# Attention scores as stacked bfloat16 products: maxima three half sequences ahead, operands and shifts filled in by transfers

## The chip, the cores and the metric

The program runs on one core of a Trainium2 chip. The metric is the device time of one execution in microseconds (us). Before the change it is 1230.39 us, the median of 3 runs (1228.69 to 1231.05).

## The reference, cut to what matters

The input is 16 sequences of 256 rows of 128 numbers, float32. Three layers follow one another; every sequence goes through them alone:

```python
x = x + 0.5 * ffn(layernorm(x))       # job m = 0..7
x = x + dilated_attention(layernorm(x))
x = x + 0.5 * ffn(layernorm(x))       # job m = 8..15

def ffn(x):                            # 16 heads of 8 features, 8 experts, top 2, hidden 512
    q, k, v = split(x @ w_qkv)
    scores = where(causal, q k^T / sqrt(8), min)
    o = softmax(scores) v @ w_o
    h = layernorm(x + o) * g1 + b1
    w = top2(softmax(h @ wg)), normalised
    moe = sum_e w_e * (gelu(h @ w1[e] + bb1[e]) @ w2[e] + bb2[e])
    return layernorm(h + moe) * g2 + b2
```

## The kernel before, in words

**Tiling.** Two sequences make a job (512 rows, 4 tiles of 128); there are 16 jobs, since each ffn layer has 8. Two jobs make a set; the chosen rows of a set are sorted by expert into 23 tiles of 128 rows (128 of them scattered and gathered by indirect transfers on the POOL queue), and each tile runs through one expert (`first`, `second`), three tiles in a batch, 8 batches.

**The order of work** is written out by hand in `make_order`. Time is cut in halves: a half is half of a sequence's attention, 64 halves with exponentials in all. A half has 17 slots, and each slot holds pieces of work; every engine walks through the same list, and issues its own part of each piece in that order. In each half stand two `scores` and two `exps` groups (a group is 4 of the 16 heads), two `weigh` groups, the `first` and `second` steps of three tiles, and in the slots `misc_1` to `misc_3` everything else of the jobs. Of the tile work, `first_c`, `turn_tiles` and `second_a` stand between the first `scores` and the first `exps` of a half.

**Scores and exponentials.** `scores(n, j)` of sequence n computes the scores of 4 heads with rows on partitions (L409, L413), adds the causal mask by a bfloat16 matmul (L417), and VectorE takes the row maxima (L748). They are needed only as a shift: after the 4 groups of a sequence the maxima are turned by TensorE (`shift`, L427) and VectorE adds them to the queries as extra rows (`q4s`, L765). `exps(n, j)` then computes the same scores again, transposed and with the shift (L439, L443); ScalarE takes the exponentials (L618), POOL masks them (L972), and `weigh` multiplies them by the values (L456, L460). Both kinds of group go through the same four PSUM banks `ps_quad`, in two pairs: a pair is filled by PE, emptied by VectorE (scores) or ScalarE (exps), and then filled again. So scores and exps alternate. `scores` runs 2 halves ahead of `exps`. The other pieces use a ring of 4 PSUM banks.

**Operands.** Each head has 8 features, which stand on 8 partitions of a strip of 32; four heads (i = 0..3) fill the four strips of the array. The matmuls are float32, each of which shows as two records of MATMUL and LDWEIGHTS. To get from the projection (features of all heads on 128 partitions) to the strips, ScalarE copies the keys (L608) and VectorE the queries (L733) out of PSUM, and `spread` on the SP queue writes the 256 KB to DRAM (L316), waits there until it has landed (L325), and reads it back by four transfers of 64 KB (L328) into `q4` or `k4`. For job m this happens in half 4m-4 (keys in `second_c`, queries in `end`), and the first scores of the job stand in half 4m-2.

**SP's queue** carries, in order, also the experts' weights (L351, 578 KB for each tile, 6 buffers; each load waits at L350 until the tile six before it is done), the sorted rows of a batch (L338) and the stores of tile outputs (L358).

**At the start** VectorE clears `values` and `q4` (L936, L938) and fills `k4` with -1 rows (L951); PE waits for these, and for the small inputs, before its first piece. After job 1's `spread`, SP packs the experts' weights (`pack`).

Of the kernel before, what the change touches and what calls it, by code (L numbers as in the profile page):

```python
# [25 lines left out]
SLOT = 32  # L26

# [11 lines left out]
KEPT = 6  # L39
# [13 lines left out]
def make_order():  # L53
# [37 lines left out]
    for s in range(SETS):  # L91
# [17 lines left out]
        for c in range(2):  # L109
# [9 lines left out]
            else:  # L119
# [7 lines left out]
                put(half + 1, "end", ("long_values", m, 1))  # L127
    return [p for half in range(FIRST_HALF, LAST_HALF + 1) for slot in SLOTS for p in at[half, slot]]
# [10 lines left out]
def build(nc, x, w_qkv, w_o, g1, b1, wg, w1, bb1, w2, bb2, g2, b2, out):  # L139
    x_tiles = x.rearrange("(c q) (h p) d -> c p (q h) d", q=2, p=P)  # L140
    out_tiles = out.rearrange("(c q) (h p) d -> c p (q h) d", q=2, p=P)
    parts = nc.dram_tensor("query_key_parts", [2, 2, P, TOK], F32, kind="Internal").ap()
# [5 lines left out]
    with ExitStack() as ctx:  # L148
# [9 lines left out]
        wqkv, wo, wgate = sb("wqkv", [P, 3 * D]), sb("wo", [P, D]), sb("wgate", [P, E])  # L158
        bb1_rows, bb1_t = sb("bb1_rows", [E * FC, P]), sb("bb1_t", [P, E * FC])
        g1_row, b1_row = sb("g1_row", [P, D]), sb("b1_row", [P, D])  # L160
        g2_row, b2_row = sb("g2_row", [P, D]), sb("b2_row", [P, D])
# [3 lines left out]
        row_of = sb("row_of", [P, SLOT])  # L165
# [3 lines left out]
        zeros = sb("zeros", [P, D])  # L169
# [4 lines left out]
        qk = sb("qk", [P, 2, TOK])  # L174
        q4, k4 = sb("q4", [P, 2, GROUPS, TOK]), sb("k4", [P, 2, GROUPS, TOK])
        q4s = sb("q4s", [P, 2, GROUPS, S])
# [3 lines left out]
        shift_cols = sb("shift_cols", [P, 2, 4, SLOT])  # L180
# [23 lines left out]
        weights = sb("weights", [P, WEIGHTS, ROW])  # L204
        act = sb("act", [P, ACTS, FC, P])
# [11 lines left out]

        small_in, x_in = sem("small_in"), sems("x_in", CHUNKS)
        const_dve, const_pool = sem("const_dve"), sem("const_pool")
        bias_turned, bias_ready, packed_in = sem("bias_turned"), sem("bias_ready"), sem("packed_in")  # L220
        zeroed = sem("zeroed")

        ring_full, ring_free = sem("ring_full"), sems("ring_free", RING)
# [44 lines left out]
        def tile_no(s, t):  # L268
            return TILES * s + t
# [831 lines left out]
```

## Time and profile before

| | |
|---|---|
| median of 3 runs | 1230.39 us |
| the profiled execution: its time | 1229.69 us |
| the profiled execution: its span, first to last instruction | 1227.9 us |
| busy share of the span | PE 86%, PE weight loads 69%, DVE 55%, ACT 52%, POOL 46% |
| mean granted TensorE clock | 0.935 of 2.4 GHz |
| DMA | 181 MB, 147 GB/s |

How to read it: PE is TensorE's matmuls, PEld its weight loads, DVE is VectorE, ACT ScalarE, POOL GpSimd, SP the queue that issues transfers. A matmul's record includes its way through the array, so that records of matmuls that follow one another overlap; what a matmul takes from the stream is the distance from its start to the next one's. Three stages can be told apart: only attention (to about 215 us), attention beside the experts (to about 1020 us), and the last experts alone.

### The profile page before, as it was taken

Reading aid. Unit: us, or ns where it says so; the run is one execution under the profiler, and the core shown is the slowest. Engines: PE = TensorE matmul, PEld = TensorE weight load, DVE = VectorE, ACT = ScalarE, POOL = GpSimd, SP = SyncE. Lnnn points to the kernel's source line nnn. Section 1 sums busy time; section 2 is a strip of 40 time slices with the busy share of each in tenths; the row PEclk is TensorE's granted clock in tenths of the full one; section 3 lists DMA queues with packets and bytes.
Section 4 is the critical chain, followed back from the end, with each engine's and each line's share of the span. In section 5 each row is a group of like instructions: output and inputs, shape, how many; then the busy total and the mean of one; then the engine's idle time right before and its main releaser. Section 6 shows DMA issues by size and latency. Waiting matters only on the chain. (4 is left out here: it accounts for less than half of the span.)

```text
span 1227.9 us, 29447 instructions
## 1 busy us (share of the span) xinstructions
PE 1055.9 (86%) x11041; PEld 851.3 (69%) x11041; DVE 671.8 (55%) x2097; ACT 640.2 (52%) x1377; POOL 567.9 (46%) x708
## 2 busy tenths in 40 slices
PE   1689898899999999999999999999999998777660
PEld 0456565678777777878788777878787787676560
DVE  4435656555556773666556763676556654340413
ACT  1034233366666666656566656666566667453230
POOL 1022335513554636554655636454655556544415
PEclk9589888899999999999999999999999999898795
DMA  4077010536474535564464635564464655677651
GB/s 112 9 157 165 4 35 32 175 113 192 144 205 131 169 112 159 163 181 140 116 201 131 170 124 141 159 190 143 134 184 139 193 164 173 199 244 247 196 206 43
DMA packets 116467, 180.98 MB, mean 147 GB/s; under 512 B 12360, under 2 KB 79464, under 8 KB 116328
## 3 DMA queue, kind: packets, MB, share of 16 engines
q1 hardware_dynamic: 108136, 162.32, 45.6%
q0 software_dynamic: 8192, 16.79, 4.4%
q8 instruction: 89, 1.46, 0.5%
q14 instruction: 50, 0.41, 0.1%
HBM read 145.10 MB, written 38.68 MB: 150 GB/s over the span
## 5 line engine op out<-in xcount | busy, mean ns | idle before, releaser
L748 DVE TENSOR_REDUCE part_max<-ps_quad 128x6 f32<-128x768 f32 x256 | 233.1, 952 | 161.0 <-PE ps_quad L417 161.0
L618 ACT ACTIVATE probs<-ps_quad 128x768 f32<-128x768 f32 x256 | 196.1, 809 | 214.1 <-PE ps_quad L443 213.7
L654 ACT ACTIVATE act<-ps_ring,weights 128x128 f32<-128x128 f32 x736 | 204.0, 378 | 110.7 <-PE ps_ring L537 110.0
L972 POOL TENSOR_SCALAR_AFFINE_SELECT probs<-probs 128x512 f32<-128x512 f32 x256 | 161.6, 644 | 214.7 <-ACT probs L618 210.9
L537 PE MATMUL ps_ring<-tile_t,weights 128*128 128x128 f32 x1472 | 207.4, 289 | 22.0 <-DVE tile_y L877 14.9
L537 PEld LDWEIGHTS ps_ring<-tile_t,weights 128*128 128x128 f32 x1472 | 187.2, 201 | 38.7 <-issue 30.6
L546 PE MATMUL ps_ring<-weights,act 128*128 128x128 f32 x1472 | 202.0, 284 | 10.2 <-DVE tile_y L877 6.3
L546 PEld LDWEIGHTS ps_ring<-weights,act 128*128 128x128 f32 x1472 | 182.2, 196 | 27.7 <-issue 17.0
L977 POOL TENSOR_TENSOR rstd<-var_eps,power 128x4 f32<-128x4 f32 x56 | 57.9, 1033 | 267.3 <-DVE var_eps L704 267.3
L1030 POOL DMA_INDIRECT picked<-sorted_outputs,place x128 | 123.4, 964 | 76.4 <-issue 76.3
L1017 POOL DMA_INDIRECT sorted_rows<-h_rows,place x128 | 124.3, 971 | 52.8 <-issue 34.1
L409 PE MATMUL ps_quad<-k,q 32*128 32x256 f32 x1024 | 126.4, 455 | 25.3 <-DMA q<-query_key_parts 19.5
L877 DVE TENSOR_TENSOR tile_y<-ps_ring,weights 128x128 f32<-128x128 f32 x184 | 52.5, 286 | 141.6 <-PE ps_ring L546 141.2
L443 PE MATMUL ps_quad<-q4s,k 32*128 32x256 f32 x1024 | 115.6, 387 | 0.0
L439 PE MATMUL ps_quad<-q4s,k 32*128 32x128 f32 x1024 | 95.4, 329 | 18.2 <-DVE part_max L748 18.2
L439 PEld LDWEIGHTS ps_quad<-q4s,k 32*128 32x128 f32 x1024 | 60.0, 188 | 53.4 <-DVE part_max L748 26.9
L409 PEld LDWEIGHTS ps_quad<-k,q 32*128 32x128 f32 x1024 | 57.3, 196 | 50.5 <-DMA q<-query_key_parts 22.0
L456 PE MATMUL ps_ring<-probs,values 128*32 128x256 f32 x1024 | 84.2, 401 | 4.1 <-POOL probs L972 3.6
L417 PE MATMUL ps_quad<-causal,ident_bf 128*128 128x256 bf16 x512 | 83.9, 290 | 0.0
L413 PEld LDWEIGHTS ps_quad<-k,q 32*128 32x128 f32 x1024 | 74.7, 200 | 5.1
L654 ACT ACT_TABLE_LOAD x51 | 65.4, 1283 | 23.3 <-PE ps_ring L537 21.7
L413 PE MATMUL ps_quad<-k,q 32*128 32x128 f32 x1024 | 72.5, 284 | 0.0
(130 smaller groups left out, 1355.8 us busy)
## 6 DMA issues: line engine op xcount, KB each, us to landing
weights<-expert_weights SPq DMA_DIRECT2D x184, 578.0 KB, 5.0
tile_rows<-sorted_rows SPq DMA_DIRECT2D x56, 192.0 KB, 5.3
sorted_outputs<-tile_y SPq DMA_DIRECT2D x56, 192.0 KB
query_key_parts<-qk SPq DMA_DIRECT2D x32, 256.0 KB, 3.6
k<-query_key_parts SPq DMA_DIRECT2D x64, 64.0 KB
q<-query_key_parts SPq DMA_DIRECT2D x64, 64.0 KB
sorted_rows<-zeros SPq DMA_DIRECT2D x2, 1472.0 KB, 10.6
xs<-in_L_attn_x SPq DMA_DIRECT2D x8, 256.0 KB, 6.1
```

Source lines behind the costliest of these rows:

```text
L409: pe.matmul(ps_quad[:, i, 0:S], q4[rows, par, j, at + P:at + S], k4[rows, par, j, at:at + S], start=True, stop=True, tile_position=(32 * i ...
L413: pe.matmul(ps_quad[:, i, S:3 * P], q4[rows, par, j, at:at + P], k4[rows, par, j, at:at + P], start=False, stop=True, tile_position=(32 * ...
L439: pe.matmul(ps_quad[:, i, 0:P], k4[rows, par, j, at + P:at + S], q4s[rows, n % 2, j, P:S], start=True, stop=True, tile_position=(32 * i, 0))
L443: mm = pe.matmul(ps_quad[:, i, P:3 * P], k4[rows, par, j, at:at + P], q4s[rows, n % 2, j, :], start=True, stop=True, tile_position=(32 * i ...
L537: mm = pe.matmul(bank(use)[:, f * P:(f + 1) * P], weights[:, k % WEIGHTS, f * P:(f + 1) * P], tile_t[:, n % 2, t % BATCH, :], start=True, ...
L546: mm = pe.matmul(bank(use)[:, 0:D], act[:, k % ACTS, f, :], weights[:, k % WEIGHTS, F + f * D:F + (f + 1) * D], start=(f == 0), stop=(f == ...
L618: sc.activation(probs[:, r % PROBS, 2 * a:2 * a + 2, :], ps_quad[:, 2 * a:2 * a + 2, 0:3 * P], ACT.Exp, scale=HD ** -0.5).then_inc(pair_fr ...
L654: ins = sc.activation(act[:, k % ACTS, f, :], bank(use)[:, f * P:(f + 1) * P], ACT.Gelu_apprx_tanh, bias=weights[:, k % WEIGHTS, 2 * F + f ...
L748: dve.tensor_reduce(part_max[:, :, heads, j].rearrange("p c i -> p i c"), ps_quad[:, heads, 0:3 * P].rearrange("p i (c k) -> p i c k", c=3 ...
L972: pool.affine_select(out=both, in_=both, compare_op=ALU.is_ge, fill=0.0, base=0, pattern=[[0, 2], [0, 2], [1, P]], channel_multiplier=-1). ...
L1017: pool.indirect_dma_start(sorted_h[s % 2][:, :], bass.IndirectOffsetOnAxis(place[:, s % 2, n * SET_TT + t:n * SET_TT + t + 1], 0), h_rows[ ...
L1030: pool.indirect_dma_start(picked[:, m % 2, n, tt, :], None, sorted_y[s % 2][:, :], bass.IndirectOffsetOnAxis(place[:, s % 2, n * SET_TT + ...
```

## The change

**Three bfloat16 parts.** A projection is no longer copied as float32. ScalarE writes its bfloat16 rounding (`project`), VectorE subtracts that from the projection (`rest`), ScalarE rounds the rest (`middle`), VectorE subtracts again (`low`). So query and key are each a sum of three bfloat16 numbers. A strip now has 64 partitions: 48 hold 6 products of parts (8 features each), 16 hold the shifts in two parts. Two strips, so two heads at a time, fill the array; a matmul of a head is one bfloat16 pass with 48 or 64 rows in the place of a float32 one with 32 rows. Number and widths of the matmuls per head stay. The mask matmul stays.

**Transfers.** `spread` is split in `spread_out` (two transfers of 192 KB each for queries and for keys, runs of 1 KB) and, some slots later, `spread_in` (six transfers, 768 KB for each of the two, rows of 8 KB). The shifts no longer go through VectorE: ScalarE copies them out of PSUM, and `shift_in` (two transfers) writes them to the strips of the queries.

**Order.** `scores` is 3 halves ahead; `norm` to `project` are up to one half earlier, and for job m `spread_out` and `spread_in` stand in half 4m-4 (`first_c`; `misc_1` for keys, `weigh_last` for queries), with the job's first scores in half 4m-3. `shift` moves from `misc_3` of half 2n-1 to `weigh_0` of half 2n-2.

**Start.** `values` is cleared on POOL, `q4` isn't cleared any more, the second half of the keys' -1 rows and the constants move to `keys_rest` (half -5), the bias transpose to `bias` (half -4); VectorE reorders `w_qkv` for queries and keys.

```diff
@@ make_order
-            put(half - 2, "scores_0", ("scores", n, j))
-            put(half - 2, "scores_1", ("scores", n, j + 1))
+            put(half - 3, "scores_0", ("scores", n, j))
+            put(half - 3, "scores_1", ("scores", n, j + 1))
-        put(2 * n - 1, "misc_3", ("shift", n))
+        put(2 * n - 2, "weigh_0", ("shift", n))
+        put(2 * n - 2, "first_b", ("shift_in", n))
-        put(first - 5, "misc_2", ("norm", m))
-        put(first - 5, "misc_3", ("norm_apply", m))
-        put(first - 4, "misc_1", ("turn", m))
-        put(first - 4, "misc_2", ("project", m, 1))
-        put(first - 4, "second_c", ("spread", m, 1))
-        put(first - 4, "misc_3", ("project", m, 0))
-        put(first - 4, "end", ("spread", m, 0))
+        put(first - 5, "scores_0", ("norm", m))
+        put(first - 5, "misc_1", ("norm_apply", m))
+        put(first - 5, "misc_2", ("turn", m))
+        put(first - 5, "second_c", ("project", m, 1))
+        put(first - 5, "weigh_0", ("rest", m, 1), ("project", m, 0))
+        put(first - 5, "misc_3", ("middle", m, 1))
+        put(first - 5, "first_b", ("rest", m, 0))
+        put(first - 5, "end", ("middle", m, 0))
+        put(first - 4, "scores_0", ("low", m, 1), ("low", m, 0))
+        put(first - 4, "first_c", ("spread_out", m, 1), ("spread_out", m, 0))
+        put(first - 4, "misc_1", ("spread_in", m, 1))
+        put(first - 4, "weigh_last", ("spread_in", m, 0))
@@ sync
+            def spread_out(m, which):
+                sp.wait_ge(split_ready[which], m + 1)
+                for i in range(STRIPS):
+                    sp.dma_start(parts[m % 2, which, i].rearrange("n d j t -> (d j) n t"),
+                                 qk[STRIP * i:STRIP * (i + 1), which, :, :]).then_inc(parts_out[which], 16)
+
+            def spread_in(m, which):
+                into = (q_stack, k_stack)[which]
                 if m >= 2:
+                    pair_used(sp, ("exps", 2 * m - 3, GROUPS - 1), 1)
+                elif which:
+                    sp.wait_ge(keys_set, m + 1)
+                sp.wait_ge(parts_out[which], 16 * STRIPS * (m + 1))
+                for i in range(STRIPS):
+                    for place_of_run, count in RUNS[which]:
+                        at = STRIP * i + HD * place_of_run
+                        sp.dma_start(into[at:at + HD * count, m % 2, :, :].rearrange("p j t -> p (j t)"),
+                                     parts[m % 2, which, i, 0:count].rearrange("n d j t -> (n d) (j t)")
+                                     ).then_inc(parts_in[which][m % 2], 16)
+
+            def shift_in(n):
+                freed(sp, ("shift", n))
+                if n >= 4:
+                    pair_used(sp, ("exps", n - 4, GROUPS - 1), 1)
+                for i in range(STRIPS):
+                    rows = slice(STRIP * i + STACK, STRIP * (i + 1))
+                    sp.dma_start(q_stack[rows, n // 2 % 2, :, n % 2 * S:n % 2 * S + S],
+                                 shift_rows[rows, n % 2, :].unsqueeze(1).broadcast_to([STRIP - STACK, PAIRS, S])
+                                 ).then_inc(shifted[n % 2], 16)
@@ tensor, scores (exps alike, with 64 rows)
-                    for i in (2 * a, 2 * a + 1):
-                        rows = slice(32 * i, 32 * i + SLOT)
-                        pe.matmul(ps_quad[:, i, 0:S], q4[rows, par, j, at + P:at + S], k4[rows, par, j, at:at + S],
-                                  start=True, stop=True, tile_position=(32 * i, 0))
+                    q, k = q_stack[:, par, 2 * j + a, at:at + S], k_stack[:, par, 2 * j + a, at:at + S]
+                    for i in range(STRIPS):
+                        rows = slice(STRIP * i, STRIP * i + STACK)
+                        pe.matmul(ps_quad[:, 2 * a + i, 0:S], q[rows, P:S], k[rows, :], start=True, stop=True,
+                                  tile_position=(STRIP * i, 0))
@@ scalar
+                sc.activation(qk[:, which, 0, :], bank(("project", m, which)), ACT.Copy).then_inc(split_hi[which], 1)
...
+                sc.activation(qk[:, which, 1, :], rest[:, which, :], ACT.Copy).then_inc(split_mid[which], 1)
...
+                sc.activation(shift_rows[:, n % 2, :], bank(use)[:, 0:S], ACT.Copy).then_inc(free_sem(use), 1)
@@ vector, scores, once a sequence
-                    dve.tensor_tensor(shift_cols[:, 1, :, 0:GROUPS], part_max[:, 0, :, :], part_max[:, 1, :, :],
-                                      ALU.max)
-                    dve.tensor_copy(shift_cols[:, 0, :, 0:GROUPS], part_max[:, 2, :, :]).then_inc(shift_ready, 1)
+                    dve.tensor_tensor(row_max[:, 1, :, :], part_max[:, 0, :, :], part_max[:, 1, :, :], ALU.max)
+                    step(dve.tensor_copy(row_max[:, 0, :, :], part_max[:, 2, :, :]))
+                    settle()
+                    step(dve.tensor_copy(max_hi[:, :, :, :], row_max[:, :, :, :]))
+                    settle()
+                    for qt in range(2):
...
+                        dve.tensor_copy(cols[:, :, :, :, 0], high)
+                        ins = dve.tensor_tensor(cols[:, :, :, :, 1], row_max[:, qt, :, :].rearrange(
...
-            def shift(n):
...
-                dve.tensor_tensor(q4s[:, n % 2, :, :], q4[:, n // 2 % 2, :, n % 2 * S:n % 2 * S + S],
-                                  bank(use)[:, 0:S].unsqueeze(1).broadcast_to([P, GROUPS, S]), ALU.add
-                                  ).then_inc(free_sem(use), 1)
+                dve.tensor_tensor(rest[:, which, :], bank(("project", m, which)), qk[:, which, 0, :], ALU.subtract
...
+                dve.tensor_tensor(qk[:, which, 2, :], rest[:, which, :], qk[:, which, 1, :], ALU.subtract
```

## Rows read from the trace of the kernel before

**Rows 1.** The page: busy time of each engine, and the granted clock in 40 slices.
```profile
PE 1055.9 (86%) x11041; PEld 851.3 (69%) x11041; DVE 671.8 (55%) x2097; ACT 640.2 (52%) x1377; POOL 567.9 (46%) x708
...
PEclk9589888899999999999999999999999999898795
```
**Rows 2.** Busy time in the three stages (window: length, engines, clock, DMA share, GB/s).
```profile
37.00:215.40 178.40, 154.75 (x1604) 104.67 (x1601) 100.65 (x249) 55.49 (x89) 57.48 (x74) 0.85 0.30 68
215.40:1020.40 805.00, 766.49 (x8346) 624.96 (x8344) 490.21 (x1539) 503.57 (x1048) 415.55 (x480) 0.99 0.53 157
1020.40:1228.00 207.60, 127.92 (x1075) 118.31 (x1073) 66.98 (x278) 77.94 (x234) 90.33 (x93) 0.83 0.59 188
```
**Rows 3.** The same by halves: two of the eight from 491.7 us, and their sum.
```profile
537.60:557.40 19.80, 17.55 (x178) 14.45 (x175) 14.68 (x49) 10.80 (x23) 9.45 (x12) 0.91 0.64 169
...
575.80:595.40 19.60, 17.13 (x191) 14.17 (x188) 15.98 (x71) 10.86 (x23) 7.41 (x9) 0.93 0.23 69
...
sum 138.80, PE 132.52 PEld 108.50 DVE 86.21 ACT 85.39 POOL 73.56; mean PE 16.57 PEld 13.56 DVE 10.78 ACT 10.67 POOL 9.20
```
**Rows 4.** PE in order of time, 614 to 624 us (start, length, line).
```profile
614.84 0.73 PE L409 MATMUL ps_quad<-k,q 32*128 32x256 f32 x8
...
615.72 0.61 PE L417 MATMUL ps_quad<-causal,ident_bf 128*128 128x256 bf16 x4
616.16 1.06 PE L537 MATMUL ps_ring<-tile_t,weights 128*128 128x128 f32 x8
...
618.70 0.52 PE L439 MATMUL ps_quad<-q4s,k 32*128 32x128 f32 x8
...
619.58 0.64 PE L456 MATMUL ps_ring<-probs,values 128*32 128x256 f32 x8
...
621.87 0.70 PE L409 MATMUL ps_quad<-k,q 32*128 32x256 f32 x4 [0.34 <-ACT probs L618]
...
623.87 1.06 PE L490 MATMUL ps_ring<-wo,attn_feat 128*128 128x128 f32 x8
```
**Rows 5.** Groups by line: count, then busy us and mean ns, then idle before.
```profile
L748 DVE TENSOR_REDUCE part_max<-ps_quad 128x6 f32<-128x768 f32 x256 | 233.1, 952 | 161.0 <-PE ps_quad L417 161.0
L618 ACT ACTIVATE probs<-ps_quad 128x768 f32<-128x768 f32 x256 | 196.1, 809 | 214.1 <-PE ps_quad L443 213.7
...
L409 PE MATMUL ps_quad<-k,q 32*128 32x256 f32 x1024 | 126.4, 455 | 25.3 <-DMA q<-query_key_parts 19.5 <-ACT probs L618 4.6 <-DVE part_max L748 1.2
...
L765 DVE TENSOR_TENSOR q4s<-q,ps_ring 128x1024 f32<-128x1024 f32 x32 | 39.1, 1221 | 31.5 <-PE ps_ring L427 29.4 <-DVE tile_y L877 2.1
...
L733 DVE COPY qk<-ps_ring 128x512 f32<-128x512 f32 x16 | 11.1, 692 | 43.3 <-PE ps_ring L387 43.3
...
L608 ACT ACTIVATE qk<-ps_ring 128x512 f32<-128x512 f32 x16 | 9.6, 597 | 50.4 <-PE ps_ring L387 50.4
...
L758 DVE COPY shift_cols<-part_max 128x16 f32<-128x16 f32 x32 | 6.5, 202 | 0.0
```
**Rows 6.** SP's issues around one job's queries (517 to 548 us).
```profile
536.74 0.37 SPq L351 DMA_DIRECT2D weights<-expert_weights  x1
537.15 0.43 SPq L316 DMA_DIRECT2D query_key_parts<-qk  x1
542.57 1.33 SPq L328 DMA_DIRECT2D q<-query_key_parts  x4
```
**Rows 7.** The start, in order of time.
```profile
6.27 3.47 DVE L938 MEMSET q<- 128x4096 f32 x1 [0.80 <-issue]
...
35.37 1.25 PE L409 MATMUL ps_quad<-k,q 32*128 32x256 f32 x8 [12.55 <-DMA q<-query_key_parts]
```
**Rows 8.** PE from 549 us, and the clock of 3.2 us behind it.
```profile
549.74 0.49 PE L439 MATMUL ps_quad<-q4s,k 32*128 32x128 f32 x4 [1.92 <-DVE part_max L748]
...
551.46 0.79 PE L456 MATMUL ps_ring<-probs,values 128*32 128x256 f32 x8
...
552.00:555.20 3.20, 3.20 (x24) 2.81 (x17) 2.08 (x13) 1.21 (x3) 1.16 (x2) 0.50 0.02 6
```

More of the change, by code:

```diff
@@ L26 @@
 SLOT = 32
+STRIPS = 2
+STRIP = 64
+PAIRS = HEADS // STRIPS
+PRODUCTS = 6
+RUNS = (((0, 2), (2, 3), (5, 1)), ((0, 3), (3, 1), (4, 2)))
+STACK = HD * PRODUCTS
+KEPT = 6
 JOBS = 2 * CHUNKS
@@ L309, in pack @@
                     sp.dma_start(sorted_h[i].rearrange("(t p) d -> p t d", p=P),
[L310 to L329 removed]
+                                 zeros.unsqueeze(1).broadcast_to([P, TILES, D])).then_inc(zeroed, 16)
@@ L386, in project @@
                 take(pe, use)
-                pe.matmul(bank(use), wqkv[:, which * D:(which + 1) * D], xn_t[:, :], start=True, stop=True
+                pe.matmul(bank(use), w_qk[:, which, :], xn_t[:, :], start=True, stop=True
                           ).then_inc(ring_full, 1)
@@ L451, in weigh @@
                     freed(pe, ("values", n // 2))
+                if j == 0 and n == 0:
+                    pe.wait_ge(values_set, 1)
                 pe.wait_ge(selected, 2 * EXP_NO["exps", n, j] + 2)
@@ L617, in exps, with shift @@
                     pair_used(sc, ("exps", n, j), a)
-                    sc.activation(probs[:, r % PROBS, 2 * a:2 * a + 2, :], ps_quad[:, 2 * a:2 * a + 2, 0:3 * P], ACT.Exp,
+                    sc.activation(probs[:, r % PROBS, 2 * a:2 * a + 2, :], ps_quad[:, 2 * a:2 * a +
+                    2, 0:3 * P], ACT.Exp,
                                   scale=HD ** -0.5).then_inc(pair_free[a], 1)
+            def shift(n):
+                use = ("shift", n)
+                if n >= 2:
+                    sc.wait_ge(shifted[n % 2], 16 * STRIPS * (n // 2))
+                full(sc, use)
+                sc.activation(shift_rows[:, n % 2, :], bank(use)[:, 0:S], ACT.Copy).then_inc(free_sem(use), 1)
             def weigh(n, j):
@@ L934, in long_values, with keys_rest @@
                 ins.then_inc(free_sem(use), 1)
-            step(dve.memset(values[:, :, :, :, :], 0.0))
+            def keys_rest():
+                for j in range(PAIRS):
+                    ins = dve.tensor_scalar(k_stack[:, 1, j, :], pair_rows[:, j:j + 1].broadcast_to([P, TOK]), -1.0,
+                                            None, ALU.mult)
+                ins.then_inc(keys_set, 1)
+                dve.memset(long_xn[:, :, D:D + 1], float(RATE))
+                dve.memset(chosen_bf[:, :, SET_TT, :], 0.0)
+                dve.tensor_copy(ident_bf[:, :], ident[:, :])
+                dve.tensor_reduce(phase_of[:, :], ident[:, :].rearrange("p (m r) -> p r m", r=RATE), AX.X, ALU.add
+                                  ).then_inc(bf_ready, 1)
@@ L953, in _ @@
-            ins.then_inc(const_dve, 1)
-            pieces = {"norm": norm, "norm_apply": norm_apply, "project": project, "values": project_values,
-                      "scores": scores, "shift": shift, "rows": rows, "attn_out": attn_out, "mid_norm": mid_norm,
+            step(dve.tensor_reduce(pair_rows[:, :], row_of[:, STACK:STRIP].rearrange("p (j c) -> p j c", c=2), AX.X,
+                                   ALU.add))
+            settle()
+            for j in range(PAIRS):
+                ins = dve.tensor_scalar(k_stack[:, 0, j, :], pair_rows[:, j:j + 1].broadcast_to([P, TOK]), -1.0, None,
+                                        ALU.mult)
@@ new lines, in _ @@
+            ins.then_inc(keys_set, 1)
+            dve.wait_ge(w_in, 16)
+            for which in range(2):
+                ins = dve.tensor_copy(w_qk[:, which, :].rearrange("p (i d j) -> p i d j", i=STRIPS, d=HD),
+                                      w_given[:, which * D:(which + 1) * D].rearrange("p (j i d) -> p i d j", j=PAIRS,
+                                                                                      i=STRIPS))
+            ins.then_inc(weights_turned, 1)
+            pieces = {"keys_rest": keys_rest, "norm": norm, "norm_apply": norm_apply, "rest": rest_of, "low": low,
+                      "values": project_values,
+                      "scores": scores, "rows": rows, "attn_out": attn_out, "mid_norm": mid_norm,
```

192 lines of the change are left out of this document (93 added, 99 removed).

## The prediction

> **What bounds the kernel now.** I read the page first: TensorE is busy for 86% of the span, VectorE for 55%, ScalarE for 52% [rows 1]. A mean over stages says little, so the windows by stage come next. The reader is to see that there are three kernels in one [rows 2]. Up to 215 us there is only attention, PE is busy 155 of 178 us at a granted clock of 0.85. From 215 to 1020 us the experts run beside attention: PE is busy 766 of 805 us (95%) at 0.99, which is the 2.4 GHz level nearly all the time. Behind 1020 us the change touches nothing. So 805 of the 1228 us are bound by PE. The windows by half [rows 3] show how even that is: eight halves take 138.8 us, PE fills 132.5, DVE 86.2, ACT 85.4. But in two halves of the eight DVE is busy 14.7 of 19.8 and 16.0 of 19.6 us, and there PE idles and the clock falls to 0.91 and 0.93.
>
> PE in order of time [rows 4] gives what one group of 4 heads takes from the stream, start to start. Scores that aren't interrupted: 614.84 to 616.16, 1.32 us, of which the mask is 0.44 (615.72 to 616.16). Scores where the second pair of banks comes late: 621.87 to 623.87, 2.00 us. Exps: 618.70 to 619.58, 0.88 us; interrupted ones 549.74 to 551.46, 1.72 us [rows 8]. In the view whole groups are the more frequent, and I take 1.6 us for scores and 1.1 us for exps, 2.7 us together. There are 1024/8 = 128 such groups of each [rows 5], two of each in a half.
>
> **Matmuls: the gain.** Of a whole scores group 0.88 us are float32 matmuls, 4 heads side by side. The only bfloat16 price in the trace is the mask's: 256 columns over the whole array every 0.44/4 = 0.11 us [rows 4]. At that rate, a pair of 64-row strips side by side should cost 0.11 for 256 columns and half of it, 0.055, for 128; two pairs make 0.33 us. About 0.10 us goes to the first weight load. So scores become 0.33 + 0.10 + 0.44 = 0.87 us, exps 0.43, together 1.3. The bound from above is that two strips don't run side by side: 0.66 in place of 0.33, twice, so 1.96 us. I take 1.3, because the four strips of today plainly overlap (8 records of 455 ns mean in a row of 0.73 us [rows 4, 5]). That takes 1.4 us a group and 2.8 us a half off PE; over the 805/16.8 = 48 halves of the middle stage 134 us.
>
> **What of it is given back.** The waits don't shrink with the matmuls. Each group is followed by two reduces of 0.95 us or two exponentials of 0.81 us [rows 5], which free or fill the same banks; the cover on PE between them (an expert tile's step is 8 records at 0.11 us, 0.9 us) stays as it is, and where a half has only that much between `scores` and `exps`, the second pair now waits 0.3 us longer, because the first pair's matmuls no longer hide so much of the second reduce. That is up to 0.6 us a half. In the two halves of eight with 14.7 and 16.0 us of DVE, DVE becomes the bound: PE would need 17.1 - 2.8 = 14.3, DVE 16.0. I give back 0.9 us a half in all and keep 1.9, x 48 = 91 us. In the first stage PE is less full; there a group's cycle is scores, two reduces, exps, exponentials, and what leaves that cycle is the part of the matmuls not under a reduce, some 1.1 us a group, 2.2 a half. Of its 15 halves some 12 have that form: 26 us, of which I take 17, for the transfers below.
>
> **VectorE.** Removed: the shift's add, 32 x 1.22 = 39 us, and 16 query copies, 11 us. Added: 64 subtractions of 512 columns, by the copy's 0.69 us [rows 5] 44 us, as long as their two bfloat16 operands bring nothing (half of it if they do), and five more small operations a sequence of about 0.2 us, 32 us with their waits. Net +26 us at most, 0.4 us a half, in the mean 10.8 of then about 15. Only in the two full halves does it show, and it is in the 0.9. **ScalarE.** Added: 48 copies of 0.60 us (queries' first part, all second parts), 29 us, and 32 shift copies of half the width, between half of that and all of it, 0.4 taken, 13 us: 0.65 us a half on a mean of 10.7 [rows 3]. Cover: ScalarE waits 214 us for exps' matmuls today [rows 5]. If that cover went, the 42 us would be the price. POOL only gains the clearing of `values`, early, under PE's first waits.
>
> **Transfers, and what SP queues behind them.** One SP issue takes 0.3 to 0.4 us [rows 6]. Per job there are 4 + 12 + 4 (shifts) = 20 in place of 10, +3.4 us over four halves; behind them in the queue stand the experts' weights, loaded about a half before use, so this costs nothing unless SP is late by several us. The new wait is the point to watch. Today the queries of a job are read back over a half before their use. In the changed order the third parts are ready after the first reduces of half 4m-4, about 4 us into it; four issues end at 5.5; the write took 542.57 - 537.15 = 5.4 us today with weights ahead of it [rows 6], and is 1.5 times as large: landed at about 10. Then 12 issues of 0.34, and 1.5 MB in rows of 8 KB, some 4 us behind the last: 15 to 17 us. The job's first scores stand one half later, 14 to 17.5 us on. So of the 12 jobs in the middle stage about half wait some 2 us, +12 us; in the first stage, with halves near 10 us, three jobs wait 3 us (taken off above). The write and its read are no longer waited for in one piece on SP; `shift_in` adds a wait there, for ScalarE's shift copy, with one weight load behind it that has a half of slack. The exps that need the shifts stand over a half later.
>
> **The clock.** Idle time on PE isn't free here. Behind the wait of 1.92 us at 549.74 the granted clock is 0.50 (1.2 GHz) for 552.0 to 555.2 us [rows 8], which costs about 1.6 us of matmul work. With the new waits I expect some 9 such stretches more: +15 us. The Trainium skill says the same of TensorE in "TensorE: Matmul & The Clock Gate", Part 1 (the half rate is the default and only activity releases it), and warns that idling between bursts lets it swing; it speaks against this change, and where it decides is the rival D.
>
> **Start and end.** VectorE's clearing of the queries (3.47 us [rows 7]) and half of the key rows leave PE's way, about 5 us; the chain of four dependent copies in place of one and the larger transfers put about 5 back: 0. Scores start one half earlier, so the pipeline fills in three halves of scores alone in place of two. By two reduces a group and the matmuls around them at the lower clock I estimate 3.3 us a group then and 4.1 now: 19.8 against 16.4, +3. The end stage stays.
>
> **Sum**, against the profiled execution (1229.69 us, its span 1227.9 and 1.8 around it): 1229.7 - 91 - 17 + 12 + 15 + 3 = 1151.7. The median of the runs lies 0.7 above that execution: 1152 us.
>
> **The rivals.**
> - **A. The whole 134 us is had.** For it: DVE and ACT idle 40% of the middle stage. Against: the two DVE halves. 1229.7 - 134 - 25 + 8 + 3 = 1082 us.
> - **B. Queries and keys come late everywhere.** For it: the transfers are three times as large on the way in, one half of lead is gone, and weights share the engines. 15 jobs wait 5 us: 75 in place of 12, so 1215 us.
> - **C. Strips of 64 rows don't run side by side, or the pass isn't shorter.** Then 0.74 us a group stays; per half 1.5, less 0.6 for waits, 0.9 x 48 = 43: 1229.7 - 43 - 8 + 12 + 12 + 3 = 1206 us.
> - **D. The clock takes it back: slower.** Place: the middle stage. PE needs 16.6 - 2.8 = 13.8 us a half at full clock. At a mean of x it needs 13.8/x, plus 0.9 of waits; that passes today's 16.8 when x falls below 0.87. The first stage, with PE busy 87% of the time, has 0.85 [rows 2]. At 0.85 a half takes 17.1, +17 us over 48, nothing gained in the first stage, +12 +3: 1262 us. For it: the busy share will be about what the first stage has today. Against: [rows 3] has halves at 0.91 and 0.93 with 2.2 and 2.5 us idle, not 0.85.
>
> **Chances.** My forecast 0.61, A 0.13, B 0.08, C 0.09, D 0.09. The time given is that of the forecast. The range takes in the forecast with its bounds, B and C, and stops just above A and below D: 1090 to 1215. A difference of about 0.2% (2.5 us) is what a measurement of this kernel can tell from none. Faster by more: the forecast, A, C and nearly all of B, 0.87; within: 0.03, from B's end; slower: 0.10.
>
> **What would show it.** In the changed profile L409's successor should fall from 126 us of busy time [rows 5] to under 80, and start to start a group should take about 0.87 and 0.43. The middle stage should have halves near 15 us. PE's wait for a query transfer should be about 2 us, for 6 to 9 jobs. The granted clock in the middle stage should be 0.94 to 0.98. I am wrong in the size if that clock is below 0.9, or if PE waits for transfers over 40 us in all; I am wrong in the mechanism if bfloat16 matmuls of 256 columns on two strips start more than 0.15 us apart for each pair. In the halves with most DVE work VectorE should be busy over 90% of the time.

## The result, and the profile after

The changed kernel takes 1334.8 us (median of 10 runs, 1320.5 to 1348.1); the kernel before, run beside it, 1232.6 us (10 runs, 1227.9 to 1238.9). The ratio is 1.081, with a 95% interval of 1.077 to 1.085: slower by 8%, far outside the range given.

The page of the changed kernel: its span, its busy engines, the clock in 40 slices, and the groups that answer to those of before in [rows 1, 5]. Columns as there.

```profile
span 1328.3 us, 25838 instructions
...
PE 937.3 (71%) x8993; PEld 722.4 (54%) x8993; DVE 692.7 (52%) x2281; ACT 672.2 (51%) x1457; POOL 572.2 (43%) x710
...
PEclk9956787869897979997998989997999899988795
...
L808 DVE TENSOR_REDUCE part_max<-ps_quad 128x6 f32<-128x768 f32 x256 | 233.0, 952 | 294.9 <-PE ps_quad L459 294.9
...
L451 PE MATMUL ps_quad<-k_stack,q_stack 48*128 48x256 bf16 x512 | 68.9, 302 | 182.4 <-DMA q_stack<-query_key_parts 140.5
```

PE lost 119 us of busy time (1055.9 to 937.3), and its idle time in the span grew by 219 (172 to 391). The scores' first matmul (L451, before L409) fell from 126 to 69 us, below the 80 that the prediction named. But in front of that line alone PE now stands idle for 182 us, where it stood 25 before, and the clock row has a 6, 7 or 8 in 11 of the 30 places where [rows 1] has a 9.

The same three stages as [rows 2], in windows (length, engines, clock, DMA share, GB/s):

```profile
40.00:225.80 185.80, 98.80 (x864) 50.07 (x863) 80.63 (x198) 48.12 (x80) 34.38 (x46) 0.73 0.39 85
225.80:1109.00 883.20, 694.13 (x6965) 542.89 (x6963) 528.82 (x1752) 528.63 (x1109) 425.76 (x491) 0.91 0.60 162
1109.00:1328.00 219.00, 138.50 (x1151) 126.90 (x1151) 69.19 (x289) 90.72 (x260) 104.90 (x111) 0.84 0.60 193
```

The middle stage grew by 78 us (805 to 883) while PE's work in it shrank by 72; its clock is 0.91 in place of 0.99. The first stage grew by 7, at 0.73 in place of 0.85. The last stage's window begins at another point of the work, and nothing is read from its 11 us.

PE's waits by what ended them (total us, times, longest), for the changed kernel:

```profile
PE ps_quad L451 <- DMA q_stack<-query_key_parts: 140.5, 16, 19.7
PE ps_quad L451 <- ACT probs L670: 38.8, 72, 1.6
...
PE ps_quad L482 <- DVE part_max L808: 21.8, 39, 1.5
PE ps_quad L482 <- DMA q_stack<-shift_rows: 21.4, 1, 21.4
```

The first line is most of the case: **every one of the 16 jobs waits for its queries and keys**, 140.5 us together. Before, it was 19.5 us [rows 5]. The last line is one single wait of 21 us, for the shift rows of sequence 1. Where do they come from?

**The read back of one job.** SP's queue around job 7 of the changed kernel (start, length, source line), and PE in the same time:

```profile
459.29 2.64 SPq L335 DMA_DIRECT2D query_key_parts<-qk  x4
465.07 2.15 SPq L348 DMA_DIRECT2D k_stack<-query_key_parts  x6
467.32 2.24 SPq L348 DMA_DIRECT2D q_stack<-query_key_parts  x6
```

```profile
440.08 0.28 PE L451 MATMUL ps_quad<-k_stack,q_stack 48*128 48x256 bf16 x2
...
440.51 0.61 PE L459 MATMUL ps_quad<-causal,ident_bf 128*128 128x256 bf16 x4
440.96 1.06 PE L582 MATMUL ps_ring<-tile_t,weights 128*128 128x128 f32 x8
...
444.91 0.23 PE L482 MATMUL ps_quad<-q_stack,k_stack 64*128 64x128 bf16 x2
...
445.35 0.64 PE L501 MATMUL ps_ring<-probs,values 128*32 128x256 f32 x8
...
481.94 0.40 PE L451 MATMUL ps_quad<-k_stack,q_stack 48*128 48x256 bf16 x2 [10.27 <-DMA q_stack<-query_key_parts]
```

Read the second fence first. A scores group takes 440.96 - 440.08 = 0.88 us start to start, an exps group 0.44: the prediction said 0.87 and 0.43. Now the queue: the write is issued at 459.3, the read from 465.1 on, its last issue is over at 469.6 - and the first scores start at 481.9. The data took 12.4 us behind the last issue; the prediction had "some 4 us". PE stands still for 10.3 of them. Behind the read back SP issues three loads of expert weights (470.7 to 474.9), which share the DMA engines with it; no run here takes them away.

**The shift rows of sequence 1.** SP's queue of the changed kernel from 77 us:

```profile
78.23 20.27 SPq L320 DMA_DIRECT2D expert_weights<-in_L_ffn_w  x8
98.54 1.22 SPq L322 DMA_DIRECT2D expert_weights<-in_L_ffn_bb  x1
99.80 6.24 SPq L325 DMA_DIRECT2D expert_weights<-bb_t  x1
106.09 6.55 SPq L329 DMA_DIRECT2D sorted_rows<-weights  x2
112.68 5.73 SPq L358 DMA_DIRECT2D q_stack<-shift_rows  x2
```

`pack` stands here after job 1's `spread_in`, and issuing it takes SP from 77.6 to 112.6 us. It did so before as well, but nothing that PE needs soon stood behind it. Now `shift_in` of sequence 1 does (L358), and sequence 1's first exps (L482) wait 21.4 us for it.

### The profile page after: what moved, and what is told of

Its sections match the earlier page's. It is cut to its first block and busy times, and to the rows that moved or that the text cites. A ratio compares the mean times of both kernels' runs of the same rounds, so it can differ in the third digit from the quotient of the medians.

```text
span 1328.3 us, 25838 instructions
## 1 busy us (share of the span) xinstructions
PE 937.3 (71%) x8993; PEld 722.4 (54%) x8993; DVE 692.7 (52%) x2281; ACT 672.2 (51%) x1457; POOL 572.2 (43%) x710
## 5 line engine op out<-in xcount | busy, mean ns | idle before, releaser
L582 PE MATMUL ps_ring<-tile_t,weights 128*128 128x128 f32 x1472 | 213.0, 297 | 29.4 <-DVE tile_y L937 16.0
L582 PEld LDWEIGHTS ps_ring<-tile_t,weights 128*128 128x128 f32 x1472 | 196.8, 210 | 45.7 <-issue 43.0
L591 PEld LDWEIGHTS ps_ring<-weights,act 128*128 128x128 f32 x1472 | 189.7, 202 | 33.4 <-issue 22.2
L451 PE MATMUL ps_quad<-k_stack,q_stack 48*128 48x256 bf16 x512 | 68.9, 302 | 182.4 <-DMA q_stack<-query_key_parts 140.5
L451 PEld LDWEIGHTS ps_quad<-k_stack,q_stack 48*128 48x128 bf16 x512 | 26.2, 99 | 222.5 <-DMA q_stack<-query_key_parts 124.1
L459 PE MATMUL ps_quad<-causal,ident_bf 128*128 128x256 bf16 x512 | 90.5, 307 | 0.0
L482 PE MATMUL ps_quad<-q_stack,k_stack 64*128 64x128 bf16 x512 | 54.4, 229 | 43.1 <-DVE part_max L808 21.8
L482 PEld LDWEIGHTS ps_quad<-q_stack,k_stack 64*128 64x128 bf16 x512 | 23.2, 95 | 76.1 <-DVE part_max L808 23.7
L486 PE MATMUL ps_quad<-q_stack,k_stack 64*128 64x256 bf16 x512 | 62.9, 283 | 0.0
L686 ACT ACTIVATE attn_t<-ps_ring 128x256 f32<-128x256 f32 x128 | 49.9, 390 | 25.0 <-PE ps_ring L505 24.9
L459 PEld LDWEIGHTS ps_quad<-causal,ident_bf 128*128 128x128 bf16 x512 | 43.2, 105 | 29.9 <-issue 23.9
```

The source lines that it names most:

```text
L451: pe.matmul(ps_quad[:, 2 * a + i, 0:S], q[rows, P:S], k[rows, :], start=True, stop=True, tile_position=(STRIP * i, 0))
L459: mm = pe.matmul(ps_quad[:, i, P:3 * P], ident_bf[:, :], causal[:, :].unsqueeze(1).broadcast_to([P, 2, P]), start=False, stop=True, skip_g ...
L482: pe.matmul(ps_quad[:, 2 * a + i, 0:P], k[rows, P:S], q[rows, P:S], start=True, stop=True, tile_position=(STRIP * i, 0))
L582: mm = pe.matmul(bank(use)[:, f * P:(f + 1) * P], weights[:, k % WEIGHTS, f * P:(f + 1) * P], tile_t[:, n % 2, t % BATCH, :], start=True, ...
L591: mm = pe.matmul(bank(use)[:, 0:D], act[:, k % ACTS, f, :], weights[:, k % WEIGHTS, F + f * D:F + (f + 1) * D], start=(f == 0), stop=(f == ...
```

## The experiments

Every experiment was timed in rounds beside the kernel before, whose median was 1233.4 to 1234.0 us in each group; ratios are against that, with their 95% intervals.

**Lead one half shorter.** Scores two halves ahead as before, shift and its transfer one half later:

```diff
-            put(half - 3, "scores_0", ("scores", n, j))
-            put(half - 3, "scores_1", ("scores", n, j + 1))
+            put(half - 2, "scores_0", ("scores", n, j))
+            put(half - 2, "scores_1", ("scores", n, j + 1))
-        put(2 * n - 2, "weigh_0", ("shift", n))
-        put(2 * n - 2, "first_b", ("shift_in", n))
+        put(2 * n - 1, "weigh_0", ("shift", n))
+        put(2 * n - 1, "first_b", ("shift_in", n))
```

> Only the order is changed back: scores two half sequences ahead of the exponentials, and shift and shift_in one half later, so that a job's queries and keys have a half (about 15 us) more to arrive. Theory T (the loss is PE waiting for the read-back of queries and keys, 140.5 us in 16 waits, and the clock that falls behind each wait): the waits go except the first job's, at least 100 us are had back, 1335 to 1190..1230 us. Rival K (the clock falls because PE has less to do, whatever it waits for): the clock stays below 0.90 and the time above 1290 us. Rival S (SP is held up by shift_in's wait, 123 us in 13 waits, and brings the weights late): the new place of shift_in is no better, time above 1290 us.

Measured 1271.0 us, ratio 1.030 (1.024 to 1.035): 64 us back. Its waits on PE:

```profile
PE ps_quad L482 <- DMA q_stack<-shift_rows: 60.7, 20, 35.5
...
PE ps_quad L451 <- DMA q_stack<-query_key_parts: 33.3, 5, 19.4
```

The time lies between theory T's 1230 and the 1290 of K and S, so none of the three holds as it was put: the clock of 0.88 is K's, the place of the loss T's. The wait for queries falls from 16 times to 5, so the lead is what it depends on. But the shift rows, now issued one half before their use, come late 20 times (once by 35.5 us, behind the packing; 25 us in the other 19). The one order leaves the queries too little time, the other the shifts.

**No read back** (SP's `spread_in` returns at once from job 2 on, and PE's wait for it with it):

> The order of the change, but queries and keys are read back for the first two jobs only; jobs 2 to 15 compute with what stands in the strips (the transfers back, 14 x 1.5 MB, and PE's wait for them are left out). This gives the change without its read-back. Theory T: 1150 to 1190 us, a granted clock of at least 0.93 in the middle stage, halves of the fourth kind (24 to 26 us now) fall to about 15 to 17. Rival K: above 1250 us at a clock below 0.90. Rival S: above 1290 us, since shift_in is unchanged.

Measured 1218.3 us, ratio 0.989 (0.984 to 0.993). K and S, above 1250 and 1290 us, are out, and T's 1150 to 1190 was too low. The read back, the waits for it and the clock behind them cost 1335 - 1218 = 117 us. That also bounds what is left: with matmuls at their predicted price and no wait for queries behind the start, the change would gain 15 us and not 80. Two of the same kind of halves as in [rows 3], and the sum of eight, without the read back:

```profile
541.60:561.40 19.80, 13.95 (x144) 10.97 (x140) 14.40 (x51) 10.41 (x23) 10.38 (x13) 0.91 0.45 132
...
579.00:598.30 19.30, 15.85 (x165) 12.19 (x162) 16.10 (x71) 10.03 (x19) 7.49 (x9) 1.00 0.32 99
...
sum 135.20, PE 113.55 PEld 89.69 DVE 88.14 ACT 89.19 POOL 73.67; mean PE 14.19 PEld 11.21 DVE 11.02 ACT 11.15 POOL 9.21
```

Eight halves have 19 us less PE work than in [rows 3] (113.6 against 132.5) and take 3.6 us less. 0.45 us a half is kept, where the prediction kept 1.9.

**Which part of the read back is slow?** Three edits to its transfers alone. In the changed kernel the six runs of a job's queries or keys have 24, 16 or 8 rows. First, all runs with 16 rows (the parts are stored in the order middle, high, low, so that two neighbours serve every run; the bytes stay):

```diff
-RUNS = (((0, 2), (2, 3), (5, 1)), ((0, 3), (3, 1), (4, 2)))
+RUNS = (((0, 0), (2, 0), (4, 1)), ((0, 0), (2, 1), (4, 0)))
-                    for place_of_run, count in RUNS[which]:
-                        at = STRIP * i + HD * place_of_run
+                    for place_of_run, first_part in RUNS[which]:
+                        at, count = STRIP * i + HD * place_of_run, 2
```

> The same bytes read back, but the three parts stand in another order in DRAM, so that each of the three runs has 16 rows of 8 KB (now 24, 16 and 8). If a transfer uses only as many of the 16 engines as its row count allows, and the engines with the most rows end last (by that rule 16 rows for the fullest now, 12 then), the reads land a quarter earlier: PE's wait for them falls from 140 to about 90 us and the time by 40 to 60 us, to 1275..1295. If the destination (few neighbouring partitions at a time) limits them, nothing changes: 1325 to 1345 us.

Second, the transfers of the two strips in turn (the loop over strips inside the one over runs):

> The same six transfers for each of queries and keys, but issued alternately to the two strips (partitions 0 to 47 and 64 to 111) in place of three to the one and then three to the other. If transfers in flight at one time hold each other up because they write neighbouring partitions, the 8 KB packets (734 ns each in the mean now) get shorter, below 600 ns, and the time falls by 20 to 60 us. If engines or the reading side are the limit, the packets and the time stay, 1325 to 1345 us.

Third, each run cut in two, so that a row is 4 KB and there are twice as many transfers:

> The change, with each of the six transfers that read queries or keys back issued as two with rows of 4 KB; bytes, engines and partitions stay. If what a row costs is its bytes (the engines or their destination are the limit), a packet takes half of 734 ns, 340 to 400 ns, and the time grows only by SP's 12 more issues a job, 3.7 us: 1340 to 1390 us. If long rows hold each other up, a packet takes under 300 ns and PE's wait for them falls below 120 us.

Measured: even runs 1293.7 us, ratio 1.050 (1.044 to 1.055), the wait 103.8 us; strips in turn 1310.8, 1.063 (1.058 to 1.068), 120.1 us; rows of 4 KB 1328.5, 1.076 (1.069 to 1.084), 129.2 us. The first job's read back stands in an empty machine, so it shows the transfer by itself. In the changed kernel its last issue is over at 29.4 us and PE starts at 39.3, 9.9 us behind it (SP's queue, then PE):

```profile
27.13 2.31 SPq L348 DMA_DIRECT2D q_stack<-query_key_parts  x6
```

```profile
39.27 0.40 PE L451 MATMUL ps_quad<-k_stack,q_stack 48*128 48x256 bf16 x2 [19.66 <-DMA q_stack<-query_key_parts]
```

Windows on it (clock, DMA share and GB/s are the last three columns), each about as long as the transfer takes: of the changed kernel, then of the one with even runs, then of the one with strips in turn:

```profile
26.00:38.00 12.00, 0.00 (x0) 0.00 (x0) 0.00 (x0) 0.00 (x0) 0.00 (x0) 1.00 0.74 130
```

```profile
26.00:36.00 10.00, 0.00 (x0) 0.00 (x0) 0.00 (x0) 0.00 (x0) 0.00 (x0) 0.50 1.03 157
```

```profile
26.00:36.00 10.00, 0.00 (x0) 0.00 (x0) 0.00 (x0) 0.00 (x0) 0.00 (x0) 0.50 0.74 150
```

With 24, 16 and 8 rows the 16 DMA engines are busy for 0.74 of the time and move 130 GB/s (0.81 and 136 over the first 10 of these 12 us); with 16 rows each they are all busy and move 157. The one edit gives 41 us. The Trainium skill says it beforehand, in "DMA: Bandwidth & Descriptors", "Why a DMA increments its semaphore by 16 and not by 1": a transfer runs on the largest number of engines up to 16 that divides the slowest dimension of both its sides. So 24 rows go to 12 engines and 8 rows to 8, and the trace agrees: in the changed kernel 16 packets of this read back are in flight at 29 us, 12 from 31 to 35 us, 8 at 37 us and 4 at 38 us; with even runs it is 16 from 31 to 35 us.

But idle engines are not the whole of it. Strips in turn keeps the uneven runs and a share of 0.74, and still moves 150 GB/s, because each packet is shorter: an 8 KB packet of the read back takes 677 ns in the mean of that run, 734 in the changed kernel and 805 with even runs (mean over all 3072 packets of each trace). So the order of the transfers alone shortens the packets. They didn't fall below 600 ns as the expectation has it, but the time fell by 24 us, within its 20 to 60. And with all engines at work each packet takes longer: even runs gain from the one and lose a part to the other.

Halving the length of the rows brings 6 us, and the two ratios' intervals overlap; the 5 to 55 us more that I expected did not come. A 4 KB packet takes 300 ns, less than the 340 to 400 expected, but SP now needs 9.3 us for a job's issues in place of 4.5, so that this run doesn't show what shorter rows are worth by themselves. And 157 GB/s with all engines busy is still no fast transfer. In the middle stage of before, one half moves 234 GB/s at a share of 0.70, most of it expert weights (578 KB a tile, three tiles a half) over 128 partitions:

```profile
491.70:505.70 14.00, 13.74 (x156) 10.85 (x153) 8.07 (x22) 9.02 (x20) 9.08 (x10) 1.00 0.70 234
```

So an engine moves the bytes of the read back at about half that speed (157/1.03 against 234/0.70; by packets, 8 KB in 734 ns against the weights' 4.6 KB in 210 ns). Whether that is the few neighbouring partitions it is written to or the side it is read from, no run here tells; strips in turn changes the order on both sides.

**Packing out of the way.** `pack` is cut in pieces of one to three transfers, which follow `shift_in` of sequences 1 to 6:

```diff
-                if (kind, *at) == ("spread_in", 1, 0):
-                    pack()
+                if kind == "shift_in" and 1 <= at[0] <= 6:
+                    pack(at[0])
```

> The change, but the packing of the experts' weights is not issued in one piece behind job 1's read-back (13 transfers, 36 us on SP's queue, with the second sequence's shift_in behind them): two or three transfers follow each of the shift_ins 1 to 6. Theory P (PE's one wait of 21.4 us for shift rows comes from standing behind the packing): that wait goes, and 15 to 25 us of the time, to 1308..1322. If the wait has another cause it stays and the time is 1325 to 1345 us.

Measured 1317.0 us, ratio 1.065 (1.056 to 1.073): 18 us back, and the wait for shift rows is gone, as theory P had it. Then the three that help, even runs, strips in turn and this, together:

> Three changes together: runs of 16 rows each, issued to the two strips in turn, packing in pieces. Alone the first gave 42 us, the second 24 (against 1335). If the two act on different limits (engines with most rows, neighbouring partitions), they add up with the packing's 20: 1245 to 1260 us, PE's wait for queries and keys 60 to 90 us. If they act on the same one: 1270 to 1280 us.

Measured 1271.8 us, ratio 1.029 (1.023 to 1.036); the wait for queries is 108.2 us, no shorter than with even runs alone (103.8). So strips in turn adds nothing to even runs: the packets take 808 ns, as with even runs alone, and the first job's read back moves 154 GB/s in the same window. What limits both isn't shown; that they fill the same idle engines is not it, since strips in turn by itself left the share at 0.74.

**Two and a half halves ahead.** On top of these, with the first group of a half in `scores_1` three halves ahead, and the second in `scores_0` two ahead, so that queries and shifts both have some room:

```diff
-            put(half - 3, "scores_0", ("scores", n, j))
-            put(half - 3, "scores_1", ("scores", n, j + 1))
+            put(half - 3, "scores_1", ("scores", n, j))
+            put(half - 2, "scores_0", ("scores", n, j + 1))
-        put(2 * n - 2, "weigh_0", ("shift", n))
-        put(2 * n - 2, "first_b", ("shift_in", n))
+        put(2 * n - 1, "weigh_last", ("shift", n))
+        put(2 * n - 1, "scores_1", ("shift_in", n))
```

> As the one before, but each scores group half a half later (two and a half halves ahead), and shift and shift_in in half 2n-1 between the first and the second scores. Queries and keys get about 7 us more, which is more than the 5 to 8 us that a job still waits; the shifts keep about 8 us. If the waits for transfers are what is left: 1200 to 1225 us. If the shift then comes late, as with scores two ahead (60.7 us in 20 waits), 1240 us or more.

Measured **1210.3 us**, ratio 0.982 (0.977 to 0.987). This computes all that the reference asks for and is faster than both kernels, by 1.8% than the one before. Its waits and its middle stage:

```profile
PE ps_quad L456 <- DMA q_stack<-query_key_parts: 40.2, 6, 17.5
PE ps_quad L456 <- ACT probs L675: 34.3, 60, 2.3
PE ps_quad L487 <- DVE part_max L813: 28.0, 48, 2.4
```

```profile
230.00:1030.00 800.00, 688.01 (x7067) 543.86 (x7063) 512.10 (x1721) 544.01 (x1155) 434.59 (x502) 0.97 0.67 187
```

One more step, `turn` of a job moved from `misc_2` to `second_b` of half 4m-5, was to bring the whole chain forward:

> The fastest so far (1210 us: even runs, strips in turn, packing in pieces, scores two and a half halves ahead) with the turn of the normalised rows moved from misc_2 to second_b, ahead of the second scores, so that ScalarE's copy of it no longer stands between two adjacent PE pieces. PE waits 10.5 us in 16 waits for that copy there. If such links cost what they show: 1198 to 1205 us. If PE then waits for VectorE's rows or ScalarE in their place: 1207 to 1215 us.

Measured 1228.7 us (10 runs), ratio 0.994 (0.991 to 0.997): 18 us worse, outside both ranges; of the second expectation the cause came true and the size did not. The wait for queries stayed (39.8 us), but PE now reaches `turn` before VectorE has the normalised rows, and all that stands behind it on PE waits too. In the run before it this line had 25.0 us:

```profile
PE ps_ring L424 <- DVE xn L771: 63.6, 16, 13.8
```

**What are the matmuls alone worth?** First the changed kernel without read back and with `pack` in pieces:

> Queries and keys read back for the first two jobs only (the read-back of jobs 2 to 15 is left out, as before) and the packing in pieces: the change without both waits. It bounds what the rest of the change is worth. With the packing's 20 us off 1218: 1195 to 1203 us, so 2 to 3% under the kernel before, where the matmuls alone would allow 134 us; the halves in the middle stay as they were with no read-back, 16.8 us on average.

Measured 1197.0 us, ratio 0.973 (0.968 to 0.978). Then the kernel before, with nothing changed but its scores and exps matmuls, which take the new shape and read a constant bfloat16 tile (cut: the scores' wide matmul; the narrow one and exps alike):

```diff
-                    for i in (2 * a, 2 * a + 1):
-                        rows = slice(32 * i, 32 * i + SLOT)
-                        pe.matmul(ps_quad[:, i, 0:S], q4[rows, par, j, at + P:at + S], k4[rows, par, j, at:at + S],
-                                  start=True, stop=True, tile_position=(32 * i, 0))
+                    q = k = q_const[:, at:at + S]
+                    for i in range(2):
+                        rows = slice(64 * i, 64 * i + 48)
+                        pe.matmul(ps_quad[:, 2 * a + i, 0:S], q[rows, P:S], k[rows, :], start=True, stop=True,
+                                  tile_position=(64 * i, 0))
```

> The kernel before, in its order and with all its transfers, copies and the shift add; only the scores and exps matmuls are those of the change: bfloat16, two strips of 64 rows, in the place of four of 32, reading a constant tile (so the scores are of constants, and the splitting in three parts is left out). The price of the matmuls alone. Theory M (the prediction's sum: 2.8 us a half off PE, 1.9 of it had): 1100 to 1130 us. Theory C (the waits between the groups take most of it, as the halves with no read-back suggest, where 0.7 us a half was had): 1170 to 1205 us, PE's idle time grows by 80 us or more, half of it before scores and exps.

And the same with VectorE's row maxima taken over one third of the columns, which shortens what each pair of PSUM banks waits for:

> The one before, with each maximum taken over one third of the columns (the other two thirds are left out), so that a reduce takes about 0.4 in place of 0.95 us. If the pairs of PSUM banks and VectorE's part between scores and exps are what the waits come from (theory C), 30 us or more go off against the one before. If PE, ScalarE or the experts' chain are the limit, less than 15 us.

Measured: matmuls alone 1173.4 us, ratio 0.948 (0.940 to 0.956); with short maxima 1131.8, 0.915 (0.908 to 0.922). The waits on PE, of the first and of the second:

```profile
PE ps_quad L442 <- DVE part_max L751: 46.2, 75, 3.1
...
PE ps_ring L459 <- POOL probs L976: 21.0, 14, 2.1
PE ps_quad L411 <- ACT probs L621: 17.9, 45, 0.8
```

```profile
PE ps_quad L411 <- ACT probs L621: 24.8, 63, 0.8
...
PE ps_quad L442 <- DVE part_max L751: 13.4, 13, 2.5
```

So the matmuls are worth 60 us with no transfer, no splitting and no order changed, where the prediction took over 134 us of work off PE and kept 108. Shorten the maxima, and 42 us more come, with the wait for `part_max` falling from 75 times to 13. A part of the work of VectorE goes with them, so the 42 are not the pair's wait alone; but VectorE was busy for only 57% of the span before they were shortened. The pages of the two profiled executions split their difference of 39 us: PE idles 17 us less, and is busy 22 us less with the same matmuls, at a granted clock of 0.931 in place of 0.905.

## Why the prediction was wrong

The time splits into four parts by the medians: matmuls alone 1173.4 - 1233.6 = -60; the rest of the change without read back and packing 1197.0 - 1173.4 = +24; packing ahead of `shift_in` 1218.3 - 1197.0 = +21 (18 by the other pair of runs); read back and its waits 1334.8 - 1218.3 = +117. Each part starts where the one before it ends, so they must add up to the whole, +101 here (+102 beside the runs of its own group). The second part isn't clean: the kernel of 1173 us still has the old read back with its waits (32.8 us), and the one of 1197 us has none behind job 1, so splitting and order probably cost more than 24 us.

- **Matmuls on PE: right.** 0.88 and 0.44 us a group against 0.87 and 0.43, and PE's busy time falls by 142 us where only they changed (1055.9 to 913.6). The strips overlap, so rival C is out.
- **Read back: the step that failed most.** The prediction said "1.5 MB in rows of 8 KB, some 4 us behind the last" issue; it was 12.4 us for job 7, and 9.9 for job 0 with nothing beside it. The steps ahead of it were right: job 7's half begins at 456.0 us, its first four issues end 6.0 us later (5.5 predicted), the write has landed after 9.1 (10), the last of the 12 issues ends after 13.6 (14), and PE stands ready for the scores after 15.7 (14 to 17.5). The data came after 26.0 (15 to 17). The 4 us had no row behind them: 1.57 MB in the 8.1 us from the first issue to the end are 194 GB/s, more than the 157 that even runs reach. The sum had +12 and three first-stage jobs of 3 us. The trace has 140.5 us in 16 waits, 121 more than before, and the run without them 117 less. This is rival B's place and mechanism; its 5 us a job should have been 8, and its 0.08 far more. All the same B's 1215 was 120 us short, for it kept the gain of the forecast.
- **Given back on PE: the second.** "I give back 0.9 us a half in all and keep 1.9": 0.45 is kept without the read back, about 0.7 with packing out of the way as well (eight halves in 133.3 us, against 138.8), and 60 us in the whole kernel where only matmuls changed. There PE lost 142 us of work and idled 88 us more (172 to 260). Of these 88, 28 are exps' matmuls waiting for `part_max` (75 waits and 46.2 us in place of 25 and 18.2), 13 scores' matmuls waiting for the exponentials (17.9 against 4.6) and 13 the old read back (32.8 against 19.5). My reading is that the matmuls had lain in part beside the maxima and exponentials of the other pair; short maxima, with 42 us more, speak for it, and the rest of the 88 was not taken apart. The start of the argument, "bound by PE" because it was busy 95% of the stage, was the error under it: the share said that PE seldom stood still, not that the other engines could go faster.
- **SP at the start: missed.** "20 in place of 10 [...] costs nothing" looked at what stands behind the new issues, not at what stands ahead of them. `shift_in` came behind 35 us of packing: 21 us.
- **Splitting and order: 24 us or more where 3 were given.** Priced as covered by idle time on VectorE and ScalarE, and the start at 0; the first scores start at 39.3 us in place of 35.4 [rows 7], at 38.1 and 36.0 in the two runs that are compared here, so 2 of the 24 are there. Which of the copies, subtractions or moved pieces costs the rest was not taken apart. VectorE isn't the bound even without the read back: 16.1 of 19.3 us in its fullest half (83%), where over 90% was expected.
- **Clock: followed, didn't lead.** The middle stage has 0.91, below the 0.94 to 0.98 expected and above the 0.87 from which rival D decides. D put the loss down to PE having less to do. Where PE has less to do and doesn't wait for transfers, the middle stage has 0.97 (without the read back, 225.8 to 1009 us) and 0.96 (matmuls alone, 215.4 to 970 us), so D is out. The clock has a price all the same: without the read back the span is 114 us shorter, of which 92 are PE's idle time (391 to 299 us) and 22 its busy time (937.3 to 915.6) with the same matmuls; the sum had 15 for it. The low stretches follow waits: behind the 10.27 us of job 7 the clock is 0.50, while PE is busy throughout.

```profile
481.90:485.20 3.30, 3.27 (x20) 2.72 (x21) 1.86 (x3) 0.00 (x0) 0.00 (x0) 0.50 1.03 331
```

## What to carry to other kernels

Price a transfer from a row with the same number of partitions and the same row length, and count how many of the engines its rows keep busy, before you decide how much lead it gets; if no such row exists, let the uncertainty be the size of the transfer, not of a wait. And a busy share near 100% is no proof that cutting that engine's work pays: where it fills and waits for the same two buffers in turn, put a constant in the place of the new operand and time that first; here this would have shown 60 us in place of 108. When an issue gets on the path, list what the queue carries ahead of it, once for the start and once for the steady state.

## What I had not expected of the hardware

- Six transfers of 24, 16 and 8 rows kept 0.74 of the DMA engines' time busy, the same bytes in 16-row transfers all of it, for 41 us of 1335. The uneven ones issued to the two strips in turn moved 150 GB/s at the same 0.74, with packets of 677 in place of 734 ns.
- In transfers of 16 rows of 8 KB, at 0.92 to 1.03 of the engines' time, the read back stays at 154 to 157 GB/s. Uneven runs with rows of 4 KB gave 1328 us against 1335, nothing that can be told apart. Weights over 128 partitions run at 234 GB/s with 0.70 of the engines' time.
- An issue is no fixed price. SP took 6.24 us for one transfer of small pieces (L325) and 20.27 for the eight of L320 (15.03 for the same eight in the kernel before), where the weights took 0.37 each [rows 6]; and the two of `shift_in` took 5.73 us right behind the packing, against 1.30 in the line below, from the middle stage:

```profile
513.32 1.30 SPq L358 DMA_DIRECT2D q_stack<-shift_rows  x2
```
